# Second attention: the order of ScalarE's and VectorE's work at a change of group

### Which function is being tuned?

```python
q = (query @ wq).reshape(bs, s, N_Q_HEADS, D_K).transpose(0, 2, 1, 3)
...
q = _rope(q)          # x * cos + rot * sin
...
scores = jnp.einsum('bhgqd,bhkd->bhgqk', qg, k) / scale
masked = jnp.where(mask[:, None, None].astype(bool), scores, -1000000000.0)
w = jax.nn.softmax(masked, axis=-1)
out = jnp.einsum('bhgqk,bhkd->bhgqd', w, v)
...
return out @ wo
```

### What was edited?

At a change of group that is not the first and has a next group (g = 1 to 6), ScalarE does the swap of query tile 0, the copies of the first two turned weight tiles and the swap of query tile 1 ahead of the exponential of the fourth chunk (c = 3); before, all of these came behind it. VectorE adds late output tile 6 ahead of the maximum of chunk 2 (in the last group too), does the whole of chunk 2's normalising and the cosine of query tile 0 ahead of the maximum of chunk 3, and mixes the two steps of chunk 3's normalising (total and weights) with the cosines and rotations of the next tiles. TensorE's and GpSimd's programs are untouched, and the amount of work is the same.

```diff
--- before.py
+++ after.py
@@ -1343,15 +1343,20 @@
                     transposed(0)
                     transposed(1)
                     out_high(0)
+                if late(g) and q:
+                    swap(g + 1, 0)
+                    transposed(0)
+                    transposed(1)
+                    swap(g + 1, 1)
                 if late(g):
                     exp(g, 3)
                 for i in range(AHEAD):
                     if i == 1 and not late(g):
                         exp(g, 3)
-                    if i == AHEAD - 1 and q:
+                    if i == AHEAD - 1 and q and not late(g):
                         transposed(0)
                         transposed(1)
-                    if q:
+                    if q and (i > 1 or not late(g)):
                         swap(g + 1, i)
                 if not late(g):
                     wo_high(g, woh)
@@ -1499,13 +1504,19 @@
                     dve.wait_ge(s["mx"], CH * g + c + 1)
                     dve.tensor_tensor(chunk(c), chunk(c), rows(smax, c), ALU.subtract).then_inc(s["sub"], 1)
 
-                def normalise(c):
+                def total(c):
                     dve.wait_ge(s["expd"], CH * g + c + 1)
                     dve.tensor_reduce(stat(ssum, c), chunk(c), AX_X, ALU.add).then_inc(s["ssum"], 1)
                     dve.wait_ge(s["ssum"], CH * g + c + 1)
                     dve.reciprocal(stat(srec, c), stat(ssum, c)).then_inc(s["srec"], 1)
+
+                def weights(c):
                     dve.wait_ge(s["srec"], CH * g + c + 1)
                     dve.tensor_tensor(chunk(c), chunk(c), rows(srec, c), ALU.mult).then_inc(s["norm"], 1)
+
+                def normalise(c):
+                    total(c)
+                    weights(c)
 
                 def out_low(t):
                     for b in range(2):
@@ -1533,27 +1544,38 @@
                 less_max(1)
                 limit(3)
                 normalise(0)
-                less_max(2)
                 if late(g):
                     add(g - 1, PAIRS - 2)
+                less_max(2)
                 normalise(1)
                 if late(g):
                     add(g - 1, PAIRS - 1)
+                if late(g) and q:
+                    normalise(2)
+                    cosine(g + 1, 0)
                 if not q:
                     out_low(0)
                 if not late(g):
                     cosine(g + 1, 0)
                 less_max(3)
-                normalise(2)
+                if not (late(g) and q):
+                    normalise(2)
                 if not q:
                     out_low(1)
-                for i in range(AHEAD):
-                    if q and (i or late(g)):
-                        cosine(g + 1, i)
-                    if i == 0:
-                        normalise(3)
-                    if q and i < AHEAD - 1:
-                        rotate(g + 1, i)
+                if late(g) and q:
+                    cosine(g + 1, 1)
+                    rotate(g + 1, 0)
+                    total(3)
+                    cosine(g + 1, 2)
+                    weights(3)
+                    rotate(g + 1, 1)
+                else:
+                    normalise(3)
+                    for i in range(AHEAD if q else 0):
+                        if i:
+                            cosine(g + 1, i)
+                        if i < AHEAD - 1:
+                            rotate(g + 1, i)
                 for u in range(0, PAIRS if q else 0, 2):
                     two_low(u)
                     for i in range(u + AHEAD, min(u + AHEAD + 2, QT + 1)):
```

### What did one profiled run look like?

How to read it: one execution, slowest core, us unless ns; L and a number is a source line. 1 busy time by engine, 2 the same in 40 slices (tenths; PEclk the granted TensorE clock), 3 DMA queues, 4 the chain that set the end, 5 groups by cost and what they waited for, 6 DMA issues and landing times.

```text
span 807.8 us, 16284 instructions
## 1 busy us (share of the span) xinstructions
PE 753.6 (93%) x6156; PEld 572.5 (71%) x6156; DVE 564.4 (70%) x916; ACT 355.3 (44%) x652; POOL 320.5 (40%) x251
## 2 busy tenths in 40 slices
PE   5899999999999989789999999899899999999896
PEld 3687777777875557667777777677677677677684
DVE  4898789878944755864964864955955946946866
ACT  5566665757544223344244343433343433433322
POOL 2745754476451313451432433424423423423012
PEclk9899999999999998999999999999999999999999
DMA  8432201220047010210310310310401301200002
GB/s 302 148 119 79 75 27 54 78 78 26 28 132 185 0 53 21 80 52 1 106 52 1 104 52 0 117 39 15 141 0 35 121 0 30 74 0 27 1 1 105
DMA packets 35410, 51.63 MB, mean 64 GB/s; under 512 B 5675, under 2 KB 17963, under 8 KB 35379
## 3 DMA queue, kind: packets, MB, share of 16 engines
q1 hardware_dynamic: 35235, 50.93, 19.7%
q10 hardware_dynamic: 144, 0.29, 0.1%
HBM read 40.73 MB, written 10.49 MB: 63 GB/s over the span
## 4 chain that ended last, share of the span: by engine, by line
PE 38%; DVE 14%; issue 5%; ACT 3%; POOL 1%; DVEq 0%; ACTq 0%; POOLq 0%
PE ffn_eff_ps L87 15%; PE att_a_ps L87 15%; PE g_o_ps L1661 4%; DVE ffn_kern L1490 3%; DVE g_smax L1498 2%; ACT ffn_b_all L1305 2%; DVE ffn_kern L1500 2%; PE g_s_ps L1681 2%; DVE ffn_lora L1473 2%; DVE all_x_all L1525 1%; DVE g_ssum L1504 1%; DVE ffn_kern L1508 1%; PE g_m_ps L1159 1%; DVE ffn_b_all L1461 1%; POOL g_wol L1413 1%
## 5 line engine op out<-in xcount | busy, mean ns | idle before, releaser
L1407 POOL TENSOR_TENSOR ffn_b_all<-ffn_b_all,att_sinq 128x512 f32<-128x512 f32 x64 | 82.3, 1291 | 212.1 <-ACT ffn_b_all L1305 212.1
L1330 ACT ACTIVATE g_oh<-g_o_ps 128x512 fp32r<-128x512 f32 x56 | 30.4, 595 | 102.7 <-PE g_o_ps L1661 102.6
L1473 DVE TENSOR_TENSOR ffn_lora<-ffn_b_all 128x512 f32<-128x512 f32 x64 | 58.1, 908 | 17.1 <-POOL ffn_b_all L1407 16.8
L1413 POOL TENSOR_TENSOR g_wol<-att_wo_land,g_woh 128x512 fp32r<-128x512 f32 x28 | 41.1, 1499 | 60.9 <-ACT g_woh L1311 60.9
L432 POOL TENSOR_TENSOR ffn_b_all<-ffn_b_all,a_srec 128x1504 f32<-128x1504 f32 x16 | 43.5, 2718 | 51.4 <-DVE a_srec L494 51.4
L87 PE MATMUL att_a_ps<-att_xTh,att_wql 128*128 128x512 f32 x128 | 52.1, 407 | 11.9 <-DVE ffn_b_all L1461 9.5
L1316 ACT ACTIVATE ffn_kern<-ffn_kern 128x512 f32<-128x512 f32 x32 | 20.2, 633 | 87.7 <-DVE ffn_kern L1500 87.7
L1305 ACT ACTIVATE ffn_b_all<-ffn_eff_ps 64x512 f32<-64x512 f32 x64 | 37.9, 592 | 43.1 <-PE ffn_eff_ps L87 36.1
L1305 ACT ACTIVATE ffn_b_all<-att_a_ps 64x512 f32<-64x512 f32 x64 | 37.9, 592 | 42.1 <-PE att_a_ps L87 31.4
L87 PE MATMUL ffn_eff_ps<-att_xTh,att_wql 128*128 128x512 f32 x128 | 53.8, 420 | 2.6 <-PEq L799 1.7
L1461 DVE TENSOR_TENSOR ffn_b_all<-ffn_eff_ps,att_cosq 128x512 f32<-128x512 f32 x32 | 22.1, 689 | 46.2 <-ACT ffn_b_all L1305 46.2
(11 more groups left out here) (220 smaller groups left out, 2005.3 us busy)
## 6 DMA issues: line engine op xcount, KB each, us to landing
att_wq_land<-in_wq SPq DMA_DIRECT2D x8, 1024.0 KB, 6.0
att_wo_land<-in_wo SPq DMA_DIRECT2D x8, 1024.0 KB, 5.2
k_scratch<-ffn_kern SPq DMA_DIRECT2D x8, 512.0 KB, 2.6
v_scratch<-a_vrow SPq DMA_DIRECT2D x8, 512.0 KB, 3.3
att_kT<-k_scratch SPq DMA_DIRECT2D x8, 512.0 KB, 4.0
att_vr<-v_scratch SPq DMA_DIRECT2D x8, 512.0 KB, 3.4
a_ctx_t<-in_ctx SPq DMA_DIRECT2D x8, 256.0 KB, 3.1
a_land<-in_wk SPq DMA_DIRECT2D x8, 256.0 KB, 3.3
```

Of the source, the lines that this page charges most:

```text
L1330: act.activation(oh[:, :, :, b], o_ps[b][:], ACT.Copy).then_inc(s["ohi"], 2)
L1407: pool.tensor_tensor(t, t, sinq[:].rearrange("p (o q) -> p o q", o=1).broadcast_to([P, D // SEQ, SEQ]), ALU.mult).then_inc(s["qsin"], 1)
L1413: pool.tensor_tensor(low[:, h], wo_land[:, h], high[:, h].bitcast(F32), ALU.subtract)\
L1473: dve.tensor_tensor(qT[:, half * 8:half * 8 + 8, h, :], qcos[:, i % 2].rearrange(per_seq, q=SEQ), qsw[:, i % 2].rearrange(per_seq, q=SEQ), ...
```

### How fast was the old version?

| what | before |
|---|---|
| time, median of 3 (lowest to highest) | 808.99 us (807.88 to 809.95) |
| time of the profiled execution | 809.58 us |
| its span, from the first to the last instruction | 807.8 us |
| granted TensorE clock, mean | 0.987 |
| busy PE / DVE / ACT / POOL | 753.6 / 564.4 / 355.3 / 320.5 us (93 / 70 / 44 / 40%) |

### What did the forecast say?

TensorE was taken to bound the kernel, idling hardly except at changes of group. Six changes at 2.0 us gave 12 us, less 1 us: 809 - 11 = 798 us, 8 times in 10 between 794.5 and 803.5.

### Did it help?

The edit saved 1.1% of the run time.

The kernel takes 800.26 us (median of 4 runs, 797.77 to 801.64) where the kernel before, timed beside it, takes 809.47 us: a ratio of 0.9888, 95% interval 0.9864 to 0.9913. That is 9.2 us, with the interval from 7.0 to 11.0. The profiled execution has a span of 799.4 us (before 807.8) at a granted TensorE clock of 0.988 (before 0.987).

The account below looks back on a forecast made before the run.

Parts of the forecast that it names:

- The wait that should vanish: Before query tile 2 at a change of group: 1.40 us of TensorE idleness, waiting for tile 0's cosine, should vanish.
- The gain at tile 2: At each of six changes of group: 1.40, 0.39 and an estimated 0.2 us won, 2.0 us each, 12 us in all.
- The idle times: TensorE before query tiles 2, 0 and 1: 1.40 us, 0.39 us and an estimated 0.2 us, all counted as won.
- What was given back: Fourth chunk and rotations finish later on VectorE, tile 3's cosine perhaps a few tenths late for output tile 0: 1 us off.
- The way named for a slower end: Fourth exponential slides some 2.4 us, VectorE passes it to output tiles; 0.5 us net lost per change, 812 us; slower: 0.03.

### Why was the prediction right, and where its sum was not?

The forecast was 798 us: 2.0 us won at each of six changes of group, 12 us, less 1 us in all. The kernel went from 809.5 to 800.3 us. Times below that are said to be "behind the late tile" are counted from the first matmul of output tile 6 of the group before, with which a change of group begins; query tiles are the next group's, and output tile 0 is the group's first.

**The main cause.** TensorE makes query tile 2 in the bank of query tile 0, and waited there for VectorE's cosine of tile 0. The change makes this cosine start 2.9 us earlier (10.54 in place of 13.43 us behind the late tile): ScalarE's swap no longer stands behind the fourth exponential, and VectorE no longer does chunk 3's maximum and subtraction first. Tile 2 starts 2.57 us earlier, and the wait of 1.40 us before it is gone. From one change to the next 1.23 us of that are left (57.30 in place of 58.53 us), 7.4 us in six changes. With ScalarE's new order alone tile 2 won 0.33 us, and the time fell by 0.2% only; VectorE's new order can't run without ScalarE's, since its cosine would then wait for a swap that itself waits for VectorE.

**The wait that should vanish did.** The forecast had the cosine end ahead of the matmuls that turn the first two weight tiles, and tile 2 start behind these without a wait. That is what the trace shows, in all six changes.

**The gain at tile 2 was put too low.** The sum took 1.40 us of idleness before tile 2, 0.39 us before tile 0 and an estimated 0.2 us before tile 1: 2.0 us. It was 2.57 us. The idle times shown are shorter than the delays, as these rows of the kernel before tell (the last matmul ahead of tile 0, and the turning of two tiles ahead of tile 2):

```profile
...
456.49 0.40 PE L87 MATMUL ffn_eff_ps<-g_woh,g_oh 128*128 128x512 f32 x1
...
463.20 0.60 PE L1681 MATMUL g_s_ps<-all_small,ffn_kern 128*128 128x128 f32 x4
...
```

Idleness is counted from the end of a matmul as the profile models it, 0.40 us behind its start, but where nothing waits the next starts 0.23 us behind it. Tile 0 started 0.79 us behind the matmul at 456.49, so 0.56 us were lost there and not 0.39. Tile 2 started 2.00 us behind the turning, where it is 0.35 us now, so 1.65 us were lost and not 1.40. With 0.30 us before tile 1 that makes 2.5 of the 2.57 us.

**The idle times were added as if each were worth its length, and they are not.** The addition of a late output tile to x, moved forward, removed the idleness before query tile 0. Yet with this one move taken back the kernel after has output tile 0 0.15 us earlier, and its time is 0.9899 of before against 0.9888, well within both intervals. Alone, on the kernel before, the same move is worth 4.3 us: 0.9 us at each change, more than the idleness before tiles 0 and 1. It took VectorE's weights of chunk 1 out of GpSimd's low parts of the output weights, beside which they had taken 1.58 in place of 0.69 us. In the kernel before, making GpSimd wait for those weights, with nothing moved on VectorE, brought them to 0.69 us as well; it gave 4.4 us and had tile 2 start at 12.35 in place of 14.17 us behind the late tile. So most of what tile 2 won could also be had without the new order.

**What was given back was put too low: this is the term that was furthest off.** The forecast took off 1 us in all, because the fourth chunk and the rotations finish later on VectorE and query tile 3's cosine, which frees the bank of output tile 0, might come a few tenths late. Output tile 0 waited 1.13 us for that cosine at each change, and of 2.57 us won 1.31 us were left there, and 1.23 us from change to change: 8.0 us of the 15.4 us won at tile 2 in six changes went again. The reason is VectorE's path to that cosine, beside GpSimd. The rotation of tile 0 waits 0.56 us for GpSimd's sine and then takes 1.64 us, and the weights of chunk 3 take 1.28 us, where either takes 0.68 or 0.69 us alone. The lateness goes on through ScalarE: it has two swapped copies, the swap of tile 2 waits 2.35 us until the rotation of tile 0 has freed one, and the cosine of tile 2 waits for that swap. With the sine cut to a quarter of its columns, rotation and weights took 0.68 us each and the wait of 1.13 us was gone. With the weights of chunk 3 moved behind the cosine of tile 4, about half of the wait stayed (0.52 to 0.59 us), and the rotation that took their place was stretched to 1.28 us by the same sine. The forecast had priced none of the operations on that path beside GpSimd, though the trace of the kernel before has VectorE's weights of chunk 1 at 1.58 us and its subtraction of chunk 3 at 1.65 us beside GpSimd.

**The way named for a slower end was there only in part.** It had the fourth exponential slide by some 2.4 us and VectorE pass all of that on to the output tiles. The exponential did slide, from 11.53 to 13.60 us behind the late tile. But it was not what made VectorE late: it had ended at 463.07 us (462.44 + 0.63), and VectorE took the sum of chunk 3 at 465.26 us, right behind the stretched rotation of tile 0.

**The errors partly cancel, and that is luck.** The gain was put 3.4 us too low (12 against 15.4 us) and what was given back 7.0 us too low (1 against 8.0 us): 7.4 us by the traces, against the 11 us forecast. The measured 9.2 us has an interval from 7.0 to 11.0 us, so whether anything beyond the 7.4 us belongs to the change isn't settled; 0.95 us of the difference of the two profiled spans lies ahead of the first changed group.

### What carries over to other kernels?

Find which chain ends last before a wait, and follow it past the wait that goes to the next buffer that the same chain frees: here half of what was won at the first wait came back as a wait in the other bank. Idle times of one engine aren't worth their sum: here those before tiles 0 and 1 were worth nothing once the bank of output tile 0 set the pace. When work of VectorE or GpSimd is moved, look at which operations then run side by side: the same operation took 0.69 or 1.58 us by its place alone.

### What did the runs show of the hardware?

A VectorE operation on 128x512 float32 with both operands in SBUF took 0.68 or 0.69 us alone. Where an elementwise operation of GpSimd on two operands in SBUF was under way when it began, it took from 0.71 us (the subtraction of chunk 3, in the kernel before with GpSimd held back) to 1.78 us (the rotation of tile 0, in the kernel before with the early addition alone). A cosine of the same size, with one operand in PSUM, took 0.69 us beside the sine of tile 0 (it began at 462.43 us; the sines ran from 461.81 us on). The stretch goes with the place, not with the kind: weights of chunk 1, of chunk 3, the subtraction and the rotations all showed it in one run and not in another. In the kernel after, the end of the stretched operation follows the end of GpSimd's: the subtraction of chunk 3 ended 0.54 us after the low parts (460.68 + 1.72 against 456.21 + 5.65 us), the rotation of tile 0 0.54 us after the sines (463.69 + 1.64 against 461.81 + 2.98 us), and the weights of chunk 3 0.56 us after the sine of tile 2 (467.28 + 1.28 against 466.71 + 1.29 us). It goes the other way too: the rotation of tile 2, begun at 470.28 us, took 0.68 us, and the sine of tile 3, begun behind it at 470.54 us, took 1.54 us where that of tile 2 took 1.29 us.

The Trainium skill, page "SBUF — State Buffer", section "Who interferes with whom", says that a VectorE instruction with two SBUF inputs contends with a GpSimd instruction that reads SBUF. The Trainium skill, same page, section "Summary: rules for kernel authors", says that the second one to issue then waits until the first has finished. The traces agree as far as they go: the three operations above ended 0.54 to 0.56 us after GpSimd's, and the quarter of the sine brought the rotation of tile 0 back to 0.68 us. Spans on GpSimd are rough, so no run here shows when exactly the operation got hold of what it waited for.
